# Attention of a graph network: TensorE's five banks of message products placed at other points of the step

## The diff under test

TensorE's banks 2, 3 and 4 of step g-2's messages are multiplied as step g begins, ahead of the transpose of L. Bank 0 of step g-1's messages follows the two products that turn the carries, ahead of the first spreads and the transpose of CM; bank 1 follows the last spread. VectorE adds all 15 chunks of step g-2 in step g: the chunks 0 to 8 between the two additions that form LP and L, the rest where they stood, and none behind the carries. The last step (`left == 0`) keeps the order of before.

```diff
--- before.py
+++ after.py
@@ -2450,12 +2450,13 @@
                 block_terms(0)
                 turn_keys(0)
                 spread(0, 0, range(J))
-                sums(-2, -2, range(4))
+                sums(-2, -2, range(2))
 
                 def step(i, u, g, left):
+                    pe.wait_ge(s_ms, g + 4)
+                    sums(g - 2, u - 2, (2, 3, 4))
                     hold(pe, s_l, g + 2)
                     pe.transpose(pl, L[:].rearrange("p h j -> p (h j)"), ident[:]).then_inc(s_lt, 1)
-                    sums(g - 2, u - 2, (4,))
                     if left != 0:
                         block_terms(g + 1)
 
@@ -2468,13 +2469,16 @@
                         turn_keys(g + 1)
                     pe.wait_ge(s_mp, g + 1)
                     pe.wait_ge(s_ms, g + 4)
-                    sums(g - 1, u - 1, (0, 1, 2))
+                    if left == 0:
+                        sums(g - 1, u - 1, (0, 1, 2))
 
                     pe.wait_ge(s_cc, g + 1)
                     pe.matmul(pc[0:R, 128:129], cin[:].rearrange("o h j -> o (h j)"), ident[0:1, 0:1],
                               start=True, stop=True)
                     pe.matmul(pc[0:R, 129:130], cbk[:].rearrange("o h j -> o (h j)"), ident[0:1, 0:1],
                               start=True, stop=True).then_inc(s_col, 1)
+                    if left != 0:
+                        sums(g - 1, u - 1, (0,))
                     if left != 0:
                         spread(g + 1, u + 1, range(4))
                     hold(pe, s_r, g + 1)
@@ -2485,7 +2489,7 @@
                     pe.matmul(pf, OH[0:1, u % 4, 0, :], f1[:], start=True, stop=True).then_inc(s_fx, 1)
                     if left != 0:
                         spread(g + 1, u + 1, (J - 1,))
-                    sums(g - 1, u - 1, (3,))
+                    sums(g - 1, u - 1, (3,) if left == 0 else (1,))
                 steps(pe, step)
                 sums(N_GRP - 2, UN - 2, (4,))
                 pe.wait_ge(s_ms, N_GRP + 4)
@@ -2578,14 +2582,17 @@
                 blocks(N_GRP - 2, 8, end)
                 blocks(N_GRP - 1, 0, end)
                 blocks(-2, 0)
-                sums(-2, -2, range(8))
                 flat = "o h j -> o (h j)"
                 x_l = "p j (h c) -> p j h c"
 
                 def step(i, u, g, left):
                     c = Chain(dve, own, i, UN * n_own)
                     c.n = u * n_own
-                    before = (g - 1, u - 1)
+
+                    def last_sums(*chunks):
+
+                        if left == 0:
+                            sums(g - 1, u - 1, chunks)
 
                     def row(t, at_, n, k=HEADS):
                         return t[:, bass.ds(g * J + at_, n)][:, None, :].to_broadcast([1, k, n])
@@ -2594,9 +2601,11 @@
                     dve.wait_ge(s_x, g + 4)
                     c.mark(dve.tensor_reduce(LP[:], px_l, AX.X, ALU.add))
                     blocks(g - 2, 8)
+                    if u == 0:
+                        blocks(g - 2, 0)
                     c.join()
                     c.mark(dve.tensor_tensor(LP[:], LP[:], AE[:, :, bass.ds(g * J, J)], ALU.add))
-                    sums(g - 2, u - 2, (8,))
+                    sums(g - 2, u - 2, range(9))
 
                     if u % BY_SP == BY_SP - 1:
                         dve.wait_ge(s_sr[u // BY_SP], 16 * P * (i + 1))
@@ -2636,7 +2645,7 @@
                                            -BIG, ALU.add, ALU.max)
                     dve.tensor_tensor_scan(cbk[:].rearrange(flat)[:, ::-1], ab[:].rearrange(flat)[:, ::-1],
                                            wb[:].rearrange(flat)[:, ::-1], -BIG, ALU.add, ALU.max).then_inc(s_cc, 1)
-                    sums(*before, (0,))
+                    last_sums(0)
 
                     dve.wait_ge(s_i, g + 4)
                     dve.wait_ge(s_cc, g + 1)
@@ -2649,23 +2658,23 @@
 
                     dve.wait_ge(s_col, g + 1)
                     c.mark(dve.scalar_tensor_tensor(CM, FS, pc[0:R, 128:129], CM, ALU.add, ALU.max))
-                    sums(*before, (1,))
+                    last_sums(1)
                     c.join()
                     dve.scalar_tensor_tensor(CM, LS, pc[0:R, 129:130], CM, ALU.add, ALU.max).then_inc(s_r, 1)
-                    sums(*before, (2, 3))
+                    last_sums(2, 3)
                     dve.wait_ge(s_f, g + 1)
                     dve.tensor_scalar(f1[:], f1[:], -1.0, None, ALU.add).then_inc(s_fm, 1)
-                    sums(*before, (4,))
+                    last_sums(4)
                     dve.wait_ge(s_rt, g + 1)
                     dve.wait_ge(s_mp, g + 1)
                     dve.tensor_tensor(DL[:], L[:], pm, ALU.subtract).then_inc(s_dl, 1)
-                    sums(*before, (5,))
+                    last_sums(5)
                     dve.tensor_tensor(MSG[:, u % 2, :, XW:XW + HEADS], jh(pm),
                                       LAST[:, bass.ds(g * J, J)][:, :, None].to_broadcast([P, J, HEADS]), ALU.mult)
-                    sums(*before, (6,))
+                    last_sums(6)
                     if left != 0:
                         masks(g + 1)
-                    sums(*before, (7,))
+                    last_sums(7)
                     assert c.n == (u + 1) * n_own, (c.n, n_own)
                 steps(dve, step)
                 c = Chain(dve, own, N_GRP // UN, UN * n_own)
```

## The program it belongs to

```python
x_l = (x @ W).reshape(N, H, C)
...
logits = jax.nn.leaky_relu(a_src[src_all] + a_dst[dst_all] + a_edge, NEG_SLOPE)
m = jax.ops.segment_max(logits, dst_all, num_segments=N)
p = jnp.exp(logits - m[dst_all])
denom = jax.ops.segment_sum(p, dst_all, num_segments=N)
alpha = p / denom[dst_all]
msgs = alpha[:, :, None] * x_l[src_all]
out = jax.ops.segment_sum(msgs, dst_all, num_segments=N)
return out.reshape(N, H * C) + bias
```

## Baseline

| what | before |
|---|---|
| time, median of 3 runs | 5005.3 us (4981.1 to 5019.28) |
| the profiled execution: its own time, its span | 5007.32 us, 5005.5 us |
| PE busy, all of the span | 2461.1 us (49%) |
| VectorE (DVE) busy | 2602.1 us (52%) |
| ScalarE (ACT) busy | 1608.1 us (32%) |
| GpSimd (POOL) busy | 1872.8 us (37%) |
| message matmuls, L2440 | x3282, mean 415 ns |
| adds to ACC, L2533 | x1641, mean 297 ns |
| gathers, L2308 | x1557, mean 948 ns |
| granted TensorE clock, attention | 0.5 of full speed |

### Profiler output for the unedited kernel

One profiled execution on the slowest core, in us unless ns is written; L12 is line 12 of the kernel. 1 busy time (PEld: TensorE's weight loads), 2 busy tenths in 40 slices (PEclk: granted clock), 3 DMA queues, 4 the chain that ended last, 5 costly groups with the idle time before them and its releaser, 6 DMA issues. The chain is left out here.

```text
span 5005.5 us, 76517 instructions
## 1 busy us (share of the span) xinstructions
PE 2461.1 (49%) x19840; PEld 2056.7 (41%) x19840; DVE 2602.1 (52%) x7011; ACT 1608.1 (32%) x2523; POOL 1872.8 (37%) x1919
## 2 busy tenths in 40 slices
PE   3699999999893333323323333333333333333333
PEld 3577777877673223223223222223222222322223
DVE  2689999476654444434434444444444444444446
ACT  2577778545552112112112111111111111211121
POOL 3511113113324444444444444444444444444441
PEclk9999999999996555555555555555555555555555
DMA  3233347169883121112112111111111111111113
GB/s 112 85 145 138 150 152 177 67 232 258 245 247 118 48 51 48 46 48 52 46 48 52 46 48 50 49 49 49 50 45 52 50 45 51 49 46 51 50 46 74
DMA packets 181877, 433.73 MB, mean 87 GB/s; under 512 B 48877, under 2 KB 106074, under 8 KB 173054
## 3 DMA queue, kind: packets, MB, share of 16 engines
q1 hardware_dynamic: 68832, 273.22, 15.0%
q0 software_dynamic: 64944, 126.25, 12.9%
q10 hardware_dynamic: 47630, 28.97, 2.1%
HBM read 308.89 MB, written 120.97 MB: 86 GB/s over the span
## 5 line engine op out<-in xcount | busy, mean ns | idle before, releaser
L2308 POOL DMA_INDIRECT G<-x_tab,idx x1557 | 1475.5, 948 | 1874.2 <-ACT idx L2383 1404.9
L2440 PE MATMUL pu<-MSG,OH 128*128 128x140 f32 x3282 | 788.1, 415 | 112.5 <-issue 58.0
L2533 DVE TENSOR_TENSOR ACC<-pu,ACC 128x140 f32 x1641 | 486.6, 297 | 542.9 <-remote 334.8
L2440 PEld LDWEIGHTS pu<-MSG,OH 128*128 128x128 f32 x3282 | 712.2, 304 | 128.2 <-issue 66.2
L2336 ACT CAST ADG<-pt 128x180 bf16<-128x180 f32 x108 | 102.3, 947 | 1914.1 <-remote 1068.6
L2457 PE MATMUL pc<-ident,L 128*60 128x128 f32 x108 | 42.2, 391 | 874.1 <-issue 462.2
L2631 DVE COPY rows<-pc 1x120 f32<-1x120 f32 x108 | 29.2, 270 | 842.5 <-DMA SUMS<-in_x 764.6
L2474 PE MATMUL pc<-ident,cin 1*60 1x1 f32 x216 | 37.7, 241 | 863.8 <-DVE cbk L2637 718.4
L964 ACT CAST AE<-psA 128x784 bf16<-128x784 f32 x496 | 396.8, 815 | 171.2 <-PE psA L997 140.6
L1098 DVE TENSOR_TENSOR OHL<-iol,LH 128x2048 bf16<-128x2048 bf16 (+1 forms) x248 | 358.0, 1444 | 69.6 <-PE psA L997 53.9
L2474 PEld LDWEIGHTS pc<-ident,cin 1*60 1x60 f32 x216 | 28.6, 189 | 889.2 <-DVE cbk L2637 739.3
(11 more groups left out here) (434 smaller groups left out, 4780.6 us busy)
## 6 DMA issues: line engine op xcount, KB each, us to landing
a_tab<-AE SPq DMA_DIRECT2D x62, 1568.0 KB
G<-x_tab SPq DMA_DIRECT2D x4608, 0.5 KB
OHT<-rel_tab SPq DMA_DIRECT2D x108, 480.0 KB, 3.5
AE<-a_tab SPq DMA_DIRECT2D x60, 800.0 KB
AE<-a_tab SPq DMA_DIRECT2D x60, 768.0 KB
G<-x_tab ACTq DMA_DIRECT2D x2176, 0.5 KB
G<-x_tab,idx POOLq DMA_INDIRECT x1558
at_in<-in_edge_attr SPq DMA_DIRECT2D x26, 250.0 KB
```

The source lines that it names most:

```text
L2308: pool.indirect_dma_start(places(u)[:, j, :], None, x_tab, bass.IndirectOffsetOnAxis(ap=idx[:, u % 4, j:j + 1], axis=0)).then_inc(s_g[u % ...
L2440: mm = pe.matmul(pu[:, k[0], k[1]:k[1] + MW], OH[:, u % 4, j, :], MSG[:, u % 2, j, :], start=True, stop=True)
L2533: dve.tensor_tensor(a, pu[:, k[0], k[1]:k[1] + MW][:, None, :], a, ALU.add).then_inc(s_c, 1)
```

## Forecast, written ahead of the run

It took burst, 4 us and a chain of 8 to 13 us to bound each step. Gains of 0.6 us (share 0.35) less losses of 0.15 us (0.65), times 108, give 12 us gained: 4993 us, between 4930 and 5065.

## Measured

The kernel now needs 0.84% more time.

The changed kernel takes 5041.45 us against 5000.45 us (medians of nine runs each), a ratio of 1.0084 with a 95% interval from 1.0068 to 1.0099: slower by 41 us, where a small gain was forecast.

What follows compares the result with a forecast made beforehand.

Steps and rivals of the forecast that it cites:

- What bounds the kernel: Attention step of about 31 us: burst, 4 us, then a chain from carries to index copy of 8 to 13 us.
- The bank between the carries and the transpose: Before the transpose of CM: a bank of 1.46 to 1.75 us makes DL 0.15 us later.
- A gain of 0.6 us in a quarter to half of the steps: Steps where VectorE stands still only after the carries: the bank is done meanwhile, DL gains about 0.6 us.
- The three banks and nine adds: Ahead of L: delay it by some 2 us, inside the burst, where this costs nothing.
- The strongest way to the other side: Transpose of L behind three banks and later spreads not hidden: 0.6 us a step, 5065 us; slower by over 1% 0.20.
- What VectorE stands still for: Mid-step, until about 4.0 us after the last gather: a delivery, probably instructions, queued behind the gathers.

## Review

### Why the prediction was wrong

**The cause.** What sets the pace of a step, before and after, is SyncE's queue, which fetches 42.6 source rows a step one by one, and the changed kernel gets one row a step fewer out while GpSimd's 14 or 15 gathers (the burst) run. In the kernel before, 17.5 of the 42.6 rows are issued in the 20.9 us from the first gather until 4 us after the last; in the changed one 16.5. Outside this stretch a row takes 0.33 us, so the one row is 0.3 us a step, and the step was measured 0.24 to 0.26 us longer, some 26 of the 34 us between the spans. That the queue sets the pace was shown by taking a quarter of its rows away: the kernel before fell to 4827 us, 0.9656 of its time, and the changed one, at 1.0084 with all rows, to 4936 us or 0.9891, with no waits left for the loads that SyncE issues. With all rows SyncE waited for nothing from 2000 to 4800 us in either kernel; with fewer rows it waited 62 times, 219 us in all, in the kernel before. That the change makes the queue lose a row in the burst is read from the traces; why it does is not shown.

**What bounds the kernel: missed.** The prediction took the chain from the last gather over the carries, the differences DL and the exponentials to the next burst as the bound, and read its length behind VectorE's stop as 8 to 13 us. The spread was the sign that was overlooked: from DL to the next burst it is 5.4 us in most steps, but 10.0 us on average in one of three, where ScalarE waited for one-hot rows that stood behind 64 row fetches of 55 us in SyncE's queue. Where the chain waits for such a load, it has slack. Work taken from or added to the chain goes into it first. Making L late with one added instruction moved DL from 7.46 to 8.11 us behind the last gather, and the time between DL and the next burst fell from 7.21 to 6.63 us; the kernel took 1.0012 of the time (0.9988 to 1.0036).

**The bank between the carries and the transpose: right in size.** The change multiplies one bank of message products between the products that turn the carries and the transpose of the maximum CM. It was forecast to cost 0.15 us a step where VectorE stops ahead of the carries, and the way from the carries to DL grew by 0.19 us in such a step, to 2.79 us. It isn't the cause of the loss: with banks 0 to 2 back in their old place, this way fell to 2.00 us and the kernel took 5042.58 us, as slow as the changed one.

**A gain of 0.6 us in a quarter to half of the steps: this step failed.** It assumed that in these steps VectorE would still get past the carries within the burst, stop only behind them, and find the bank done. It did so in 31 of 92 steps before and in none after. The three banks and nine adds that the change puts ahead of the logits L were forecast to delay L by some 2 us, which they did (2.56 to 4.56 us behind the first gather), and to cost nothing, as this lies inside the burst. But L feeds TensorE's row products, which VectorE needs for the carries. They now end no sooner than 4.5 us behind the first gather, where the 31 steps that passed had 3.15 us or less, and an increment of TensorE's that late arrived only with the end of the burst. DL came 0.75 us later behind the last gather instead of 0.1 us earlier. Over 108 steps that is 81 us, an estimate of what it would cost if nothing hid it. With a quarter of SyncE's rows taken away nothing does: DL came 1.05 us later there, and the two kernels were 109 us apart. The strongest way to the other side that the prediction named was 0.6 us a step and 5065 us, from the transpose of L and the spreads not being hidden. The delay of DL was near this in size, but SyncE's queue hid most of it, and the late increments, which turn a late L into a late DL, were not in it.

**What VectorE stands still for: misread.** In mid-step VectorE stops until some 4 us after the last gather. The prediction took it for a delivery, instructions probably, queued behind the gathers. It is TensorE's semaphore increments: the row products ended at 3544.58 us and their increment arrived at 3562.70, 0.03 us ahead of VectorE's next instruction. The page before has 175 instruction packets with 2.87 MB on queue 8, 16.4 KB each, and 296 with 2.42 MB on queue 14. In only 8 of 84 bursts does one of them start between 2 us ahead of the last gather and the end of the stop. The Trainium skill (page "Runtime: NRT & Kernel Launch", section "Instruction fetch mechanics") has the sequencers fetch their instructions in blocks of 16 KiB over DMA queues of their own; the packets of queue 8 agree with that size, those of queue 14 are half of it.

**What stays open.** Why the changed kernel issues one row fewer in the burst is not settled. It isn't the lateness of L or of DL alone: kernels in which DL came 7.9 to 8.1 us behind the last gather took 0.9904, 0.9996 and 1.0012 of the time. It isn't added instructions or semaphores as such: six short instructions with a semaphore each, ahead of L, made the kernel before 1% faster, with 19.3 rows in the burst. Once in three steps, SyncE's overhead between two groups of rows (one load of one-hot rows, two waits, 32 offsets) falls into the burst, and it grew from 6.5 to 7.6 us. This doesn't settle it either: with an added reduction of about 2 us behind VectorE's last adds it was 7.3 us, and there the step was no longer and 17.6 rows came out. What the two slow kernels, the changed one and the one with banks 0 to 2 back, have in common is that VectorE's adds stand ahead of L and that banks 3 and 4 are multiplied as the step begins. No run put either of these back alone. Nor is it known where TensorE's increments are held.

### What to carry to other kernels

Before costing a chain, look for a regular wait for a load in it: if the engine that issues the load never waits itself, suspect that its queue is the bound, and that changes to the chain go into this wait first. Count what each issuing engine has to send a step, and test the bound by sending less. Where a step has a stretch in which signals arrive late (here the burst of gathers), work placed there isn't free if a signal that is needed later stands behind it.

### What the runs showed of the hardware

- While GpSimd issues its gathers (1.25 us apart), TensorE's semaphore increments arrive up to 18 us after the matmul, in order, mostly 4 us after the last gather of 14 or 15 (2.8 to 2.9 us after the last of 7 or 8). The earliest of a burst can still pass: in 61 of 92 steps of the kernel before, the row products ended less than 3.5 us behind the first gather, and their increment arrived 3.5 to 18 us later, in 31 of these steps before the burst was over.
- A row fetch of 528 bytes takes SyncE's queue 0.33 us outside a burst. In it, SyncE issues 9.7 rows in the first 6 us and then about 5 in 13 us (kernel before). Its sequencer's other instructions slow down as well: a register move took 29 ns outside a burst, and from 6 us behind the first gather until 2 us after the last three of four took over 0.5 us (median 0.70). A wait that was long met often took 0.7 us there too. The Trainium skill (page "DMA: Bandwidth & Descriptors", section "SWDGE vs HWDGE vs iDMA") has the gathers of GpSimd and the fetches of SyncE feed different queues of the same DMA engines, which take turns between them. The trace shows the fetches slowed while the gathers run, but register moves, which transfer nothing, are slowed too, and the DMA engines are busy to one or two tenths here. So turns at the DMA engines can't be all of it, and no run shows where the two meet.
- Added work can make a kernel faster: six short instructions that did nothing for the result gave 1% (0.9904, 0.9871 to 0.9937). Their trace has 19.3 of SyncE's rows issued in the 20.9 us around a burst, where the kernel before has 17.5 (on another chip); why is not shown.
